# The last two samples of a masked linear layer: weights applied to x first, four column strips each summing a quarter of the columns

**Trace summary.** One profiled execution on the slowest core, in us unless ns is written; L12 is line 12 of the kernel. 1 busy time (PEld: TensorE's weight loads), 2 busy tenths in 40 slices (PEclk: granted clock), 3 DMA queues, 4 the chain that ended last, 5 costly groups with the idle time before them and its releaser, 6 DMA issues.

```text
span 100.0 us, 1603 instructions
## 1 busy us (share of the span) xinstructions
PE 84.0 (84%) x678; PEld 30.9 (31%) x678; DVE 55.5 (55%) x61; ACT 27.2 (27%) x44; POOL 4.0 (4%) x8
## 2 busy tenths in 40 slices
PE   0069969999999999999999999759875987779970
PEld 0068941312273355223332232102110221122420
DVE  2023479247059903998558555855575555555761
ACT  1302342200362330224223322222222222227730
POOL 3000000006600000000000000000000000000000
PEclk9999999855899999999999999999999999999999
DMA  2999999999999999999999999999999999999833
GB/s 39 390 352 419 419 423 426 426 426 419 410 423 426 419 423 419 416 416 426 419 419 419 416 423 415 441 423 419 402 433 419 419 422 420 418 410 388 305 129 105
DMA packets 6876, 38.96 MB, mean 390 GB/s; under 512 B 805, under 2 KB 1125, under 8 KB 2646
## 3 DMA queue, kind: packets, MB, share of 16 engines
q1 hardware_dynamic: 6784, 38.77, 94.9%
q10 hardware_dynamic: 86, 0.10, 0.3%
HBM read 36.77 MB, written 2.10 MB: 389 GB/s over the span
## 4 chain that ended last, share of the span: by engine, by line
DMA 43%; PE 41%; DVE 10%; issue 3%; DVEq 1%
DMA raw<-in_mask_Bx4096x_ik_dram 38%; PE acc L391 11%; PE acc L386 10%; DVE sgn L282 8%; DMA x<-in_L_cond_W_dram 5%; PE gat L433 4%; PE mix L406 3%; PE acc L347 2%; PE acc L350 2%; PE gat L456 2%; PE mix L365 2%; PE acc L365 1%; PE acc L348 1%; DVE y L300 1%; PE mix L423 1%
## 5 line engine op out<-in xcount | busy, mean ns | idle before, releaser
L282 DVE TENSOR_SCALAR sgn<-raw,twice_c,minus_c 128x2048 f32<-128x2048 int32 x30 | 39.5, 1340 | 18.0 <-DMA raw<-in_mask_Bx4096x_ik_dram 16.8
L391 PE MATMUL acc<-sgn,xT 128*32 128x512 f32 (+1 forms) x256 | 34.4, 604 | 6.1 <-DVE sgn L282 6.1
L386 PE MATMUL acc<-wT,xT 128*32 128x512 f32 (+1 forms) x256 | 34.3, 612 | 0.9 <-DVE xT L270 0.9
L210 ACT ACTIVATE x<-acc 128x512 f32<-128x512 f32 x31 | 18.5, 597 | 53.6 <-PE acc L391 53.5
L391 PEld LDWEIGHTS acc<-sgn,xT 128*32 128x32 f32 x256 | 7.5, 112 | 29.3 <-DVE sgn L282 18.4
L386 PEld LDWEIGHTS acc<-wT,xT 128*32 128x32 f32 x256 | 8.2, 113 | 20.7 <-issue 20.6
L406 PE MATMUL mix<-x,w2r 128*32 128x512 f32 x62 | 8.4, 594 | 0.0
L347 PE MATMUL acc<-ident,x 128*128 128x128 f32 x8 | 2.7, 429 | 5.9 <-DMA x<-in_L_cond_W_dram 5.9
L300 DVE SCALAR_TENSOR_TENSOR y<-bias_all,w2r,mix 128x512 f32<-128x512 f32 (+1 forms) x8 | 5.9, 742 | 1.9 <-PE mix L406 1.9
L179 POOL TENSOR_TENSOR w2r<-w,ident_c 128x1024 f32<-128x1024 f32 x1 | 3.2, 3200 | 21.9 <-DVE w L295 21.9
L347 PEld LDWEIGHTS acc<-ident,x 128*128 128x128 f32 x8 | 2.2, 323 | 5.9 <-issue 5.9
(11 more groups left out here) (46 smaller groups left out, 34.0 us busy)
## 6 DMA issues: line engine op xcount, KB each, us to landing
raw<-in_mask_Bx4096x_ik_dram SPq DMA_DIRECT2D x30, 1024.0 KB, 19.1
sgn<-in_x_dram SPq DMA_DIRECT2D x2, 1024.0 KB, 11.7
out_dram<-y SPq DMA_DIRECT2D x7, 256.0 KB, 13.0
raw<-in_mask_Bx4096x_ik_dram SPq DMA_DIRECT2D x3, 512.0 KB, 18.6
x<-in_L_cond_W_dram SPq DMA_DIRECT2D x1, 1024.0 KB, 5.0
raw<-in_mask_Bx4096x_ik_dram SPq DMA_DIRECT2D x1, 256.0 KB, 18.8
raw<-in_mask_Bx4096x_ik_dram SPq DMA_DIRECT2D x2, 128.0 KB, 18.3
out_dram<-y SPq DMA_DIRECT2D x1, 192.0 KB, 2.1
```

What stands on the lines that cost most here:

```text
L210: nc.scalar.activation(x1[:, b % SLOTS, :], acc[j][:, :], ACT.Copy).then_inc(x1_ready, 1)
L282: nc.vector.tensor_scalar(sgn[:, b % SLOTS, :], raw[:, b % SLOTS, :], twice_c[:, b:b + 1], minus_c[:, b:b + 1], ALU.mult, ALU.add).then_in ...
L386: nc.tensor.matmul(bank[S * t:S * t + S, 0:w], x_of(g, j, t), wT[:, D * t + lo:D * t + lo + w], start=True, stop=False)
L391: return nc.tensor.matmul(bank[S * t:S * t + S, 0:w], x_of(g, j, t), sgn[:, slot, D * t + lo:D * t + lo + w], start=False, stop=True)
```

**Starting point.**

| What | Value |
|---|---|
| Time, median of 3 runs | 101.75 us (101.72 to 102.26) |
| Profiled execution: its own time, its span | 101.78 us, 100.0 us |
| PE busy | 84.0 us (84%) |
| DVE busy, ACT busy | 55.5 us, 27.2 us |
| DMA moved | 38.96 MB, mean 390 GB/s |
| Chain that ended last | DMA 43%, PE 41%, DVE 10%, issue 3%, DVEq 1% |

**Reference program.**

```python
# layer 0, residual
sign = 2 * mask - 1                                   # [32, 512, 512]
x = x + x @ W.T + b + (x @ sign) * coeff[:, None, None]
# layer 1, residual: rows are mixed by a 32 x 32 matrix chosen per sample
Wc = weights[condition]                               # [32, 32, 32]
x = x + einsum('bct,bcd->bdt', x, Wc)
```

**Change tried.** For samples 30 and 31 the chosen weights are multiplied into x first (`zT`), from an extra load of x in its own layout (`xn`). A column strip no longer holds one slice: it holds a quarter of the result's columns and sums over all four slices of `wT` and of `sgn` in PSUM, with the bias as a first matmul. The result is copied by ACT and DVE and stored. Samples 28 and 29 keep the second stage, with their bias added by a matmul. The finish of group 6 moves ahead of the conversions of the pieces.

```diff
 # SP
+            sp.wait_ge(y_act, 2)
+            sp.dma_start(out_v[LAST, 0:2 * S, :], y[0:2 * S, LAST, :]).then_inc(last_stored, 16)
+            sp.dma_start(quarters_v[B - 2, :, :, :], y_z[:, 0, :]).then_inc(last_stored, 16)
             sp.wait_ge(y_ready, LAST + 1)
-            sp.dma_start(out_v[LAST, 0:P - S, :], y[0:P - S, LAST, :]).then_inc(last_stored, 16)
-            sp.wait_ge(y_ready, LAST + 2)
-            sp.dma_start(out_v[LAST, P - S:P, 0:HALF], y[P - S:P, LAST, 0:HALF]).then_inc(last_stored, 16)
+            sp.dma_start(quarters_v[B - 1, 2:4, :, :], y_z[2 * S:P, 1, :]).then_inc(last_stored, 16)
 # ACT
+            act.dma_start(xn[:, :, :], x[B - 2:B, :, :].rearrange("b s d -> s b d")).then_inc(xn_landed, 16)
...
+            for b in range(3, BG + 3):
+                evacuate(b)
+            act.wait_ge(z_done, 1)
+            nc.scalar.activation(zT[:, :, :, :].rearrange("p n t d -> p (n t d)"), gat[1][:, 0:2 * T * C], ACT.Copy)\
+                .then_inc(z_ready, 1)
...
             evacuate(B - 3)
-            convert_piece(2, 0, D)
+            act.wait_ge(direct_done, 1)
+            nc.scalar.activation(y_z[:, 0, :], gat[0][:, 0:QUARTER], ACT.Copy).then_inc(y_act, 1)
+            act.wait_ge(mix_done, G)
+            nc.scalar.activation(y[0:2 * S, LAST, :], mix[1][0:2 * S, :], ACT.Copy).then_inc(y_act, 1)
             convert_piece(4, 3 * D, 3 * D + HALF)
-            evacuate(B - 2)
-            act.wait_ge(acc_done, B)
-            nc.scalar.activation(x1[:, SLOTS - 1, 0:HALF], acc[3][:, 0:HALF], ACT.Copy).then_inc(x1_ready, 1)
-            act.wait_ge(acc_done, B + 1)
-            nc.scalar.activation(x1[:, SLOTS - 1, HALF:D], gat[0][:, 0:HALF], ACT.Copy).then_inc(x1_ready, 1)
-            act.wait_ge(y_ready, LAST + 3)
-            act.dma_start(out_v[LAST, P - S:P, HALF:D], y[P - S:P, LAST, HALF:D]).then_inc(last_stored, 16)
+            act.wait_ge(direct_done, 2)
+            nc.scalar.activation(y_z[0:2 * S, 1, :], gat[1][0:2 * S, 0:QUARTER], ACT.Copy).then_inc(y_act, 1)
+            act.wait_ge(y_act, 3)
+            act.dma_start(quarters_v[B - 1, 0:2, :, :], y_z[0:2 * S, 1, :]).then_inc(last_stored, 16)
 # DVE
                     convert(B - 3)
+                    dve.wait_ge(mix_done, LAST)
+                    finish(LAST - 1, mix[0][:, :], 0, P, 0, D)
                     convert_piece(1, 2 * D, 4 * D)
-                    convert_piece(2, D, 2 * D)
+                    convert_piece(2, 0, 2 * D)
                     convert_piece(3, 2 * D, 3 * D)
                     convert_piece(5, 3 * D + HALF, 4 * D)
-            dve.wait_ge(mix_done, G)
-            finish(LAST, mix[1][0:P - S, :], 0, P - S, 0, D)
-            dve.wait_ge(mix_done, G + 1)
-            finish(LAST, acc[0][P - S:P, 0:HALF], P - S, P, 0, HALF)
-            dve.wait_ge(mix_done, G + 2)
-            finish(LAST, acc[1][P - S:P, 0:HALF], P - S, P, HALF, D)
+            dve.wait_ge(direct_done, 3)
+            nc.vector.tensor_copy(y_z[2 * S:P, 1, :], gat[1][2 * S:P, 0:QUARTER]).then_inc(y_ready, 1)
 # PE
+            def direct(n, t, values, quarters, start, stop):
+                for q in quarters:
+                    last = nc.tensor.matmul(gat[n][S * q:S * q + S, 0:QUARTER], zT[:, n, t, :],
+                                            values[:, D * t + QUARTER * q:D * t + QUARTER * q + QUARTER],
+                                            start=start, stop=stop)
+                return last
+            def spread_bias(bank, b, q, lo, w):
+                j = b % BG
+                nc.tensor.matmul(bank[S * q:S * q + S, 0:w], w2r[0:C, LAST, C * j:C * j + C],
+                                 bias_all[0:C, lo:lo + w], start=True, stop=False)
...
+            pe.wait_ge(xn_landed, 16)
+            for n in range(2):
+                for t in range(T):
+                    last = nc.tensor.matmul(
+                        gat[1][:, C * (T * n + t):C * (T * n + t) + C],
+                        xn[:, n, :].rearrange("c (a t) -> c t a", t=T)[:, t, :],
+                        w2r[0:C, LAST, C * (2 + n):C * (2 + n) + C], start=True, stop=True)
+            last.then_inc(z_done, 1)
             second_stage(0)
...
                     sample(g, j)
+                    if g == LAST - 2 and j == 1:
+                        pe.wait_ge(z_ready, 1)
+                        pe.wait_ge(colsum_ready, 1)
+                        for n in range(2):
+                            for q in range(4):
+                                spread_bias(gat[n], B - 2 + n, q, QUARTER * q, QUARTER)
+                    elif g == LAST - 2:
+                        direct(0, j - 2, wT, range(4), False, False)
+                        direct(0, j, wT, range(4), False, False)
+                    elif g == LAST - 1:
+                        direct(1, j - 1, wT, range(4), False, False)
+            direct(1, T - 1, wT, range(4), False, False)
+            pe.wait_ge(y_ready, LAST - 1)
+            for j in range(2):
+                spread_bias(mix[1], B - BG + j, j, 0, D)
             pe.wait_ge(signs_act, 1)
             for t in range(2):
-                signed(LAST, 2, acc[2], t, 0, D)
+                direct(0, t, sgn[:, SLOTS - 2, :], range(4), False, False)
             pe.wait_ge(signs, B - 1)
+            direct(0, 2, sgn[:, SLOTS - 2, :], range(4), False, False)
+            direct(0, 3, sgn[:, SLOTS - 2, :], range(4), False, True).then_inc(direct_done, 1)
+            pe.wait_ge(x1_ready, B - 2)
+            for j in range(2):
+                last = nc.tensor.matmul(mix[1][S * j:S * j + S, :], w2r[:, LAST, C * j:C * j + C],
+                                        x1[:, BG + j, :], start=False, stop=True)
+            last.then_inc(mix_done, 1)
+            pe.wait_ge(signs, B)
+            for t in range(2):
+                direct(1, t, sgn[:, SLOTS - 1, :], range(4), False, False)
+            pe.wait_ge(signs, B + 1)
+            direct(1, 2, sgn[:, SLOTS - 1, :], range(4), False, False)
             pe.wait_ge(signs_act, 2)
...
+            direct(1, 3, sgn[:, SLOTS - 1, :], range(2), False, True).then_inc(direct_done, 1)
             pe.wait_ge(signs, B + 2)
+            direct(1, 3, sgn[:, SLOTS - 1, :], range(2, 4), False, True).then_inc(direct_done, 1)
```

More of the change, by code:

```diff
@@ L41, in cond_resid_kernel @@
     HALF = D // 2
+    QUARTER = D // 4
     PIECES = [(2, 0, 2 * D), (2, 2 * D, 4 * D),
@@ L48, in cond_resid_kernel @@
     out_v = out.rearrange("(g b) s d -> g (b s) d", b=BG)
+    quarters_v = out.rearrange("b s (q e) -> b q s e", q=4)
     mask_v = mask.rearrange("b (p t) o -> b p (t o)", p=P)
@@ L84, in cond_resid_kernel @@
         bias_all = sb("bias_all", [P, D])
+        xn = sb("xn", [C, 2, D])
+        zT = sb("zT", [P, 2, T, C])
+        y_z = sb("y_z", [P, 2, QUARTER])
         twice_c = sb("twice_c", [P, B])
@@ L129, in cond_resid_kernel @@
         last_stored = sem("last_stored")
+        xn_landed = sem("xn_landed")
+        z_done = sem("z_done")
+        z_ready = sem("z_ready")
+        direct_done = sem("direct_done")
+        y_act = sem("y_act")
         block = ctx.enter_context(nc.Block())
@@ L159, in _ @@
                 store(g)
+            sp.wait_ge(y_act, 2)
+            sp.dma_start(out_v[LAST, 0:2 * S, :], y[0:2 * S, LAST, :]).then_inc(last_stored, 16)
+            sp.dma_start(quarters_v[B - 2, :, :, :], y_z[:, 0, :]).then_inc(last_stored, 16)
             sp.wait_ge(y_ready, LAST + 1)
-            sp.dma_start(out_v[LAST, 0:P - S, :], y[0:P - S, LAST, :]).then_inc(last_stored, 16)
-            sp.wait_ge(y_ready, LAST + 2)
-            sp.dma_start(out_v[LAST, P - S:P, 0:HALF], y[P - S:P, LAST, 0:HALF]).then_inc(last_stored, 16)
-            sp.wait_ge(last_stored, 48)
+            sp.dma_start(quarters_v[B - 1, 2:4, :, :], y_z[2 * S:P, 1, :]).then_inc(last_stored, 16)
+            sp.wait_ge(last_stored, 64)
             sp.wait_ge(stored, 16 * LAST)
@@ L223, in _ @@
             copy_x(1, 2)
-            for b in range(3, B - 3):
+            for b in range(3, BG + 3):
[3 more added lines that the diff above has]
+                .then_inc(z_ready, 1)
+            for b in range(BG + 3, B - 3):
                 evacuate(b)
@@ L317, in _ @@
             dve.wait_ge(bias_ready, 1)
-            for g in range(LAST):
+            for g in range(LAST - 1):
                 dve.wait_ge(mix_done, g + 1)
@@ L474, in _ @@
+            direct(1, T - 1, wT, range(4), False, False)
+            pe.wait_ge(y_ready, LAST - 1)
+            for j in range(2):
+                spread_bias(mix[1], B - BG + j, j, 0, D)
             pe.wait_ge(signs_act, 1)
             for t in range(2):
-                signed(LAST, 2, acc[2], t, 0, D)
+                direct(0, t, sgn[:, SLOTS - 2, :], range(4), False, False)
             pe.wait_ge(signs, B - 1)
-            for t in range(2, T):
-                last = signed(LAST, 2, acc[2], t, 0, D)
@@ L480, in _ @@
-            last.then_inc(acc_done, 1)
```

(4 more changed lines are left out.)

**Estimate beforehand.** Mask loads bound the kernel until about 88 us, then a serial tail ends it. Issuing the last store near 96.45 instead of 98.00 gave 101.75 - 1.55 = 100.2 us, likely 99.4 to 101.3.

**After the run.** The kernel now needs 1.5% more time.

| What | Before | After |
|---|---|---|
| Time, median | 101.81 us | 103.4 us |
| Ratio, 95% interval | | 1.0147 (1.0124 to 1.0170) |
| Profiled execution: its own time, its span | 101.78 us, 100.0 us | 103.22 us, 101.4 us |
| PE busy | 84.0 us | 89.3 us |
| Last conversions of the mask start (DVE) | 93.03 | 93.80 |

The change made the kernel 1.5% slower. Each median is of four executions; one of the changed kernel's, 105.0 us, was in a slower state and is left out of the ratio. The last three lines of the table divide the 1.4 us between the two spans: the mask arrives 0.77 us later; from the last conversions to the last store issue it takes 3.80 us instead of 4.97 (-1.17); from that issue to the end 3.8 us instead of 2.0 (+1.8).

A forecast was written before the change was run, and what follows sets the result against it.

The forecast's parts named there:

- The sum: Whole kernel: 101.75 us less 1.55 us from the earlier last store issue, giving 100.2 us.
- the span ends at 100.0, so 2.0 us of it is store: End of the kernel before: last store issued at 98.00, span ending at 100.0, so 2.0 us is store.
- the forecast gain of 1.55 us: Serial tail: last store issued near 96.45 instead of 98.00, taking 1.55 us off 101.75.
- The extra load shifts the mask by about 0.3 us: Mask loads: the extra 131 kB of x delays the mask by about 0.3 us at 390 GB/s.
- The loop pays about 4 us of PE, and its idle time absorbs that: PE loop: 2.0 us for z, the rest bias and linear parts; idle 2.7 (60-76 us) and 1.65 (76-84) should absorb it.
- The last issue comes at 96.45 instead of 98.00: Tail: sample 30's products until 94.35, ACT's mix copy until 95.1, conversion until 95.7, then last products and a 0.35 us copy.
- Slower, if 128-column matmuls cost twice their share, using up the loop's idle time: PE loop and tail: weight loads do not hide, tail grows about 1.8 us, giving 102.0; chance of slower 0.09.

**Why the prediction was wrong.**

It was forecast that the kernel would take 100.2 us instead of 101.75; it took 103.4. Two costs are the main cause of the outcome. The sum took no account of the first and held the second at 0.3 us, and a run of its own bears on each:

- **The final stores** are written quarter by quarter, from a destination of 2 x 32 x 128 (4 x 32 x 128 for sample 30). They run on few of the 16 DMA engines: behind the last issue the DMA share was 0.27 and then 0.14, where it had been 0.77. From the last issue to the end it took 3.8 us instead of 2.0. In a variant that leaves the chosen weights out of samples 30 and 31, so that PE has no delay to make up, splitting the last two stores into four of 32 x 128, with nothing else changed, gave 102.59 us instead of 103.34.
- **The extra load of x**, 128 KB at the start, cost 1.0 us by the ratio: put alone into the kernel before, where nothing read it, it gave 102.83 us beside 101.68 (ratio 1.0101).

The Trainium skill, "DMA: Bandwidth & Descriptors", section "Why a DMA increments its semaphore by 16 and not by 1", says that a DMA issued from SP or ACT runs on the largest number of engines up to 16 that divides the slowest dimension of both its patterns. By that, a destination that begins with 2 gets two engines, and one that begins with 4 gets four. The trace agrees: 0.14 of 16 is 2.2, and 0.27 of 16 is 4.3.

Point by point:

- *"the span ends at 100.0, so 2.0 us of it is store"*: the step that failed. The sum took these 2.0 us over to a store of another shape. They became 3.8 us, which alone turns the forecast gain of 1.55 us into a loss of 0.25. Of the 2.95 us between the forecast span (100.0 - 1.55) and the measured one (101.4), 1.8 are this step.
- *The extra load shifts the mask by about 0.3 us*: mis-sized. It was worked out from 131 kB at 390 GB/s. In the changed kernel the last conversions started 0.77 us later, and with the load alone 0.87 us later. The DMA engines were busy throughout, but moved 278 GB/s instead of 406 between 7 and 9 us.
- *The loop pays about 4 us of PE, and its idle time absorbs that*: right in the median, wrong in size. The eight narrow matmuls that multiply the chosen weights into x (the z stage) took 3.9 us instead of the 2.0 estimated: they were priced like the narrow matmuls before them, whose stationary operand loads in 187 ns, and theirs took 324. While they ran the granted clock fell: it was 0.50 from 39 to 45 us, where it had been 1.00. PE was busy without a break from 60 to 88 us, and had just caught up at 88.88; in a second trace of the same kernel it had no idle time up to the tail. Leaving the z stage out gave 103.34 us beside 103.26, so none of it was in the median. It was a near thing: with only the last two stores split, PE entered the z stage 2.0 us later, did not catch up, and the kernel took 104.08 us.
- *The last issue comes at 96.45 instead of 98.00*: it came at 97.52 on ACT and 97.60 on SP. From ACT's copy of mix on, the tail ran as forecast: ACT copied mix (95.62) and then converted the last piece (96.12), PE's last products waited for that, and from the start of the copy to the last issue it took 1.98 us (forecast 1.95). The 1.1 us arose in front of the copy, which started at 95.62 instead of 94.5. The mask was late by 0.77 us where the sum held 0.3. And on PE, a linear quarter product of sample 31 (0.22 us) and the bias of samples 28 and 29 (0.98) ran from 92.53 to 93.72, in front of the sign products of sample 30, whose pieces had been converted by 93.34; the forecast had counted bias and linear parts to the loop. These products ended at 94.73 instead of 93.5. Moving the bias forward was not tried. With the last piece converted ahead of the copy of mix and the stores split, the stretch from the last conversions to the last issue fell from 3.80 to 3.43 us.
- *Slower, if 128-column matmuls cost twice their share, using up the loop's idle time*: the price was not the one feared. Four slices of four matmuls (32 records) took 1.01 us, 0.25 for each four, against 0.21 by half of the 256-column ones (0.43). The idle time was used up all the same, by the z stage and the lower clock.

So the gain that was forecast exists: the stretch from the last conversions to the last issue shrank by 1.17 us. It was given back by the load (+0.77 at the mask) and the stores (+1.8), which sum to the 1.4 us between the spans. With the last stores split, the last piece converted ahead of the copy of mix, and sample 30 stored ahead of samples 28 and 29, the kernel came to 101.68 us, level with the kernel before, with the load still there.

Two things stay open. The split brought back 0.75 us of the 1.8. The store of sample 30, which still began with 4, is not all of the rest: with that store issued first, at 95.36, the end still came 2.86 us behind the last issues. Each queue then has one issue more, and in the variant with split stores and without the z stage the stores' packets moved until 99.5 us, 1.65 us behind the start of the last issues (1.2 in the kernel before), with another 1.4 us from there to the end (0.8 before). Why the end comes later behind the last packet is not shown. And why a load of 128 KB costs three times its bytes was not tried.

**What to carry to other kernels.**

When a kernel ends in a store, price the store by its shape, not by its bytes: look at the DMA share behind the last issue, and if it is a small fraction while no compute engine works, give the transfer a first dimension that spreads, or split it. When a stream of loads bounds the kernel, bytes put beside it near the start are paid at the end, and not by their size alone: here 0.3 us by the bytes came to 1.0. Price narrow matmuls by how their stationary operand is read, and look for an instruction of similar layout to price them by. And check that work moved into a stretch with idle time leaves the engine time to catch up before the tail, with its clock as the trace shows it and not as it was before, and that no part of it is left in front of the tail.

**What the runs showed of the hardware.**

- Here narrow matmuls lost PE its clock although PE showed no idle time. After 1.9 us of 1-column and, from 37.93, the 32-column matmuls of z, the granted clock fell in the slice 38 to 39 us and stood at 0.50 (the lower level, 1.2 GHz) from 39 to 45 us, also under the 512-column matmuls that followed. The fall is in all four traces of kernels with z; in the four without z the clock was 1.00 from 39 to 45 us, with the 1-column matmuls still there.
- Loading a 32 x 128 stationary operand took 307 to 327 ns in the z stage, where it is read with a stride of four elements, and 181 to 187 ns in the stage just before, where it is contiguous. The clock has no part in it. In the second trace of the changed kernel the granted clock was 1.00 from 38.3 to 40.1 us and 0.50 from 40.3 to 42, and the loads of these two windows took the same time (one load stands in both):

```profile
L496 PEld LDWEIGHTS gat<-w2r,xn x8: 308/325/325, 38.4 to 40.0; 32*128 32x128 f32 x8
L496 PEld LDWEIGHTS gat<-w2r,xn x9: 325/325/325, 40.0 to 41.9; 32*128 32x128 f32 x9
```

- Two stores whose destinations begin with 2, issued on two queues 0.08 us apart, went one after the other: the one from ACT, issued at 97.52, moved its packets only from 99.8 us on, when the one from SP, issued at 97.60, was nearly done. With 2.2 of 16 engines busy throughout from 99 to 100 us, the two must have shared the same engines.
- A 128 KB load of 2 KB runs beside a saturated stream lowered what the busy DMA engines moved, from 406 to 278 GB/s over 2 us.
